# A graph layer keeps its normalised rows on chip: the first edges' rows by a 0/1 matrix on TensorE, ten places instead of twelve for rows by source

**Trace summary.** One profiled execution on the slowest core, in us unless ns is written; L12 is line 12 of the kernel. 1 busy time (PEld: TensorE's weight loads), 2 busy tenths in 40 slices (PEclk: granted clock), 3 DMA queues, 4 the chain that ended last, 5 costly groups with the idle time before them and its releaser, 6 DMA issues.

```text
span 328.9 us, 4182 instructions
## 1 busy us (share of the span) xinstructions
PE 307.1 (93%) x1381; PEld 196.9 (60%) x1381; DVE 253.9 (77%) x434; ACT 176.4 (54%) x437; POOL 157.5 (48%) x148
## 2 busy tenths in 40 slices
PE   0899999999999899999999999959988999999995
PEld 0687688755667566567675756646644555356543
DVE  4655536555999999998679898489989999898254
ACT  3864443272367664858566547545338586383202
POOL 3030048306778777778557887647787420000000
PEclk9999999999999999999999999978999999999999
DMA  7999979999999999999999999999999999999504
GB/s 264 403 383 409 387 245 316 365 411 357 362 368 414 411 408 409 410 408 410 417 410 409 410 410 408 417 411 410 410 409 410 411 406 410 406 409 409 199 0 128
DMA packets 34425, 122.06 MB, mean 371 GB/s; under 512 B 4058, under 2 KB 4570, under 8 KB 34404
## 3 DMA queue, kind: packets, MB, share of 16 engines
q0 software_dynamic: 19008, 69.21, 53.8%
q1 hardware_dynamic: 14004, 47.34, 37.2%
q10 hardware_dynamic: 1392, 5.24, 3.9%
HBM read 115.49 MB, written 6.29 MB: 370 GB/s over the span
## 4 chain that ended last, share of the span: by engine, by line
DMA 34%; PE 25%; POOL 21%; DVE 9%; issue 8%; ACT 3%; ACTq 0%; DVEq 0%
DMA Gq<-q_ho,ids 33%; PE psG L852 13%; POOL Gq L383 11%; POOL Gp L369 9%; PE psG L963 5%; DVE Gp L668 2%; PE psG L1071 2%; PE psG L1066 1%; DVE Gp L672 1%; DMA xs<-x 1%; PE psW L902 1%; ACT h L404 1%; DVE Wl L621 1%; ACT Wh L413 1%; DVE st L597 1%
## 5 line engine op out<-in xcount | busy, mean ns | idle before, releaser
L668 DVE TENSOR_TENSOR Gp<-Gp,Gq 128x1024 f32<-128x1024 f32 x65 | 79.4, 1221 | 25.2 <-DMA Gq<-q_ho,ids 22.7
L383 POOL DMA_INDIRECT Gq<-q_ho,ids x60 | 73.7, 1229 | 42.5 <-issue 14.9
L369 POOL DMA_INDIRECT Gp<-p_ho,ids x60 | 66.3, 1105 | 45.2 <-DMA p_ho<-T 24.7
L994 PE MATMUL psG<-W,hT 128*128 128x512 f32 x192 | 85.1, 594 | 0.0
L672 DVE SCALAR_TENSOR_TENSOR Gp<-Gp,wa 128x1024 f32<-128x1024 f32 x65 | 79.1, 1217 | 0.4
L478 ACT ACTIVATE RW<-ohs,ewh 128x256 fp32r<-128x256 f32 x66 | 33.2, 504 | 55.0 <-DVE ohs L659 50.8
L994 PEld LDWEIGHTS psG<-W,hT 128*128 128x128 f32 x192 | 35.6, 191 | 39.2 <-issue 38.7
L902 PE MATMUL psW<-RW,ohd 128*128 128x256 f32 x264 | 45.0, 293 | 0.1
L902 PE MATMUL psA<-RL,ohd 128*128 128x256 f32 x240 | 36.7, 298 | 4.1 <-ACT RL L488 3.5
L902 PEld LDWEIGHTS psW<-RW,ohd 128*128 128x128 f32 x264 | 36.7, 191 | 3.4 <-issue 2.9
L902 PEld LDWEIGHTS psA<-RL,ohd 128*128 128x128 f32 x240 | 31.5, 196 | 9.4 <-ACT RL L488 8.5
(11 more groups left out here) (178 smaller groups left out, 357.4 us busy)
## 6 DMA issues: line engine op xcount, KB each, us to landing
W<-weights SPq DMA_DIRECT2D x63, 512.0 KB, 7.5
Gp<-weights SPq DMA_DIRECT2D x8, 512.0 KB, 10.4
Gq<-weights SPq DMA_DIRECT2D x4, 512.0 KB, 13.0
pre_f<-weights SPq DMA_DIRECT2D x3, 512.0 KB, 8.9
xs<-x SPq DMA_DIRECT2D x2, 512.0 KB, 3.8
h_rows<-h ACTq DMA_DIRECT2D x1, 1024.0 KB, 7.0
pre_l<-weights SPq DMA_DIRECT2D x2, 512.0 KB, 8.1
p_ho<-T ACTq DMA_DIRECT2D x2, 512.0 KB, 5.4
```

The source lines that it names most:

```text
L369: nc.gpsimd.indirect_dma_start(out=Gp[:, i % NP, :], out_offset=None, in_=p_oo if t <= OO_TILES else p_ho, in_offset=bass.IndirectOffsetOn ...
L383: nc.gpsimd.indirect_dma_start(out=Gq[:, i % NQ, :], out_offset=None, in_=q_oo if t <= OO_TILES else q_ho, in_offset=bass.IndirectOffsetOn ...
L668: nc.vector.tensor_tensor(Gp[:, i % NP, :], Gp[:, i % NP, :], Gq[:, i % NQ, :], ALU.add).then_inc(s_sum, 1)
L994: last = nc.tensor.matmul(psG[:, 2 * t + half, :], hT[:, k, t * P:(t + 1) * P], W[:, s, half * HALF:(half + 1) * HALF], start=u != 1 and k ...
```

**Timings so far.**

| what | value |
|---|---|
| median of 3 runs | 330.76 us (328.76 to 331.03) |
| profiled execution, its time | 330.71 us |
| its span | 328.9 us |
| TensorE busy | 307.1 us (93%) |
| VectorE busy | 253.9 us (77%) |
| ScalarE busy | 176.4 us (54%) |
| moved by DMA | 122.06 MB, mean 371 GB/s |

**Reference program.**

```python
h = relu(layernorm(x))                                   # 256 x 1024
feat = concat([h[src], h[dst]], axis=1)                  # 8448 x 2048
e_hh = relu(feat[:128] @ W_hh + b_hh)
e_oo = relu(feat[128:768] @ W_oo + b_oo)
e_ho = relu(feat[768:] @ W_ho + b_ho)
logit = concat([e_hh, e_oo, e_ho]) @ W_a + b_a
alpha = softmax of logit over the edges of each dst
z = segment_sum(alpha * h[src], dst)
nf2 = concat([h, z], axis=1)
x = x + concat([relu(nf2[:64] @ W_hn + b_hn), relu(nf2[64:] @ W_on + b_on)])
h = relu(layernorm(x))
W = zeros(1024, 1024).at[src, dst].add(edge_weight)
x = x + h @ W.T + L1_bias
```

**Modification.** h is no longer stored, gathered and loaded back. `h` gets memory of its own and is not overwritten, and the memory for that comes from `Gp`, which has ten places instead of twelve. The ids of the first 128 edges, sources and then destinations, are loaded as a row of 256 into every partition; VectorE compares them with the node number of the partition, which gives the 0/1 matrix `chosen`. Behind the second table TensorE multiplies h by it, in 16 matmuls of 256 columns (`rows_of_first`), which gives the transposed rows without a transpose. The copies of the second table out of PSUM now precede those of these rows, and the counts of the first six tiles stand behind the first two of the 16 steps instead of ahead of them.

```diff
-NP = 12
+NP = 10
...
-        xs, h = shared(("xs", [P, NT, D], f32), ("h", [P, NT, D], f32))
-        _, hs = shared(("gp_low", [P, NP - 2, D], f32), ("hs", [P, 2, D], f32))
+        h = sb("h", [P, NT, D], f32)
+        xs, = shared(("xs", [P, NT, D], f32))
...
+            sp.dma_start(first[:, :], first_ids.broadcast_to((P, N))).then_inc(s_first, 16)
...
-            sp.wait_ge(s_hst, 16)
-            sp.wait_ge(s_used, ROWS_AT + NT)
-            sp.dma_start(rows_h, by_tile(h_rows)).then_inc(s_hr, 16)
...
-            pool.wait_ge(s_hst, 16)
-            for c in range(2):
-                nc.gpsimd.indirect_dma_start(out=hs[:, c, :], out_offset=None, in_=h_rows,
-                                             in_offset=bass.IndirectOffsetOnAxis(ap=ids[:, 0, c:c + 1], axis=0)
-                                             ).then_inc(s_hg[c], 16)
...
-            act.wait_ge(s_h, NT)
-            act.dma_start(by_tile(h_rows), h[:, :, :]).then_inc(s_hst, 16)
...
-            highs(KC + 3, KC + 4)
+            highs(KC + 3, 2 * KC)
+            evac_even(1)
             for r in range(4):
-                highs(KC + 4 + r, KC + 5 + r)
                 act.wait_ge(s_hsT, r + 1)
-                nc.scalar.copy(hsT[:, r // 2, 4 * (r % 2):4 * (r % 2) + 4, :],
-                               psB[:, r % 2, :].rearrange("p (k e) -> p k e", e=P)).then_inc(s_hsTc, 1)
-            evac_even(1)
+                nc.scalar.copy(hsT[:, 2 * r:2 * r + 2, :, :],
+                               psB[:, r % 2, :].rearrange("p (k c e) -> p k c e", c=2, e=P)).then_inc(s_hsTc, 1)
...
+            for c in range(NT):
+                nc.vector.tensor_scalar(chosen[:, c, :], first[:, :], node[:, c:c + 1], None, ALU.is_equal
+                                        ).then_inc(s_chosen, 1)
...
             for k in range(KC):
                 split_chunk(KC + k, k, True)
-                r = k
-                if r < 4:
-                    if r % 2 == 0:
-                        pe.wait_ge(s_hg[r // 2], 16)
-                    if r >= 2:
-                        pe.wait_ge(s_hsTc, r - 1)
-                    for q in range(4):
-                        kk = 4 * (r % 2) + q
-                        last = nc.tensor.transpose(psB[:, r % 2, q * P:(q + 1) * P],
-                                                   hs[:, r // 2, kk * P:(kk + 1) * P], ident[:, :])
-                    last.then_inc(s_hsT, 1)
+
+            def rows_of_first(r):
+
+                if r >= 2:
+                    pe.wait_ge(s_hsTc, r - 1)
+                for k in (2 * r, 2 * r + 1):
+                    for c in range(NT):
+                        last = nc.tensor.matmul(psB[:, r % 2, k % 2 * N:(k % 2 + 1) * N], h[:, c, k * P:(k + 1) * P],
+                                                chosen[:, c, :], start=c == 0, stop=c == NT - 1, skip_group_check=True)
+                last.then_inc(s_hsT, 1)
...
-            pe.wait_ge(s_hsTc, 4)
-            early_counts()
+            pe.wait_ge(s_chosen, NT)
+            for r in range(4):
+                rows_of_first(r)
             bias(1, everyone, 0, 1)
             for c in range(2):
                 for k in range(KC):
                     n = c * KC + k
+                    if n < KC and n % 2 == 0:
+                        pe.wait_ge(s_hsTc, n // 2 + 1)
...
+                    if n == 1:
+                        pe.wait_ge(s_hsTc, 4)
+                        early_counts()
-                    i = n - 2
+                    i = n - 3
                     if 0 <= i < len(EARLY):
                         count(i, EARLY[i:i + 1])
...
-                    ins = nc.tensor.matmul(whole(psW)[:, k * NH:(k + 1) * NH], rows_h[:, j, k * P:(k + 1) * P],
+                    ins = nc.tensor.matmul(whole(psW)[:, k * NH:(k + 1) * NH], h[:, j, k * P:(k + 1) * P],
```

More of the change, by code:

```diff
@@ L67 @@
 LAST_SLOT = [(FREED + n) % NP for n in range(2 * (KC - LAST_TOP))]
-ROWS_AT = FREED + len(LAST_SLOT)
-ROW_SLOT = ROWS_AT % NP
-HN_AT = ROWS_AT + NT
+HN_AT = FREED + len(LAST_SLOT)
 HN_IN_GP = 4
@@ L88 @@
 assert FREED_Q % NQ + 3 <= NQ
-assert ROW_SLOT + NT <= NP
 def uses_before(q):
@@ L97, in uses_before, with gnn_block @@
     return gone + PRE + 1 if gone < TOPS else TOPS + PRE + (gone - TOPS) // 2 + 1
-def gnn_block(nc, x, edge_ids, edge_w, weights, bias_rows, w_a, b_a, l1_bias, out):
+def gnn_block(nc, x, edge_ids, first_ids, edge_w, weights, bias_rows, w_a, b_a, l1_bias, out):
     f32, f32r, bf16, i32 = mybir.dt.float32, mybir.dt.float32r, mybir.dt.bfloat16, mybir.dt.int32
@@ L104, in gnn_block @@
     AX = mybir.AxisListType
-    h_rows = nc.dram_tensor("h_rows", (N, D), f32, kind="Internal").ap()
     p_ho = nc.dram_tensor("p_ho", (N, D), f32, kind="Internal").ap()
@@ L122, in shared @@
                 return [part.enter_context(nc.sbuf_tensor(*m)) for m in makes]
-        _, hsT = shared(("t_low", [P, 2, NT, D], f32), ("hsT", [P, 2, KC, P], f32))
+        _, hsT = shared(("t_low", [P, 2, NT, D], f32), ("hsT", [P, KC, 2, P], f32))
         x1, AT, Wd, h2, h2T = shared(("x1", [P, NT, D], f32), ("AT", [P, NT, N], f32), ("Wd", [P, NT, N], f32),
@@ L150, in gnn_block @@
         hn_w += [W[:, (TOPS + 2 * LAST_TOP + n) % WSLOTS, :] for n in range(KC - HN_IN_GP)]
-        rows_h = Gp[:, ROW_SLOT:ROW_SLOT + NT, :]
         brep = Gp[:, BREP_SLOT, :]
@@ L163, in gnn_block @@
         iota = sb("iota", [P, N], f32)
+        first = sb("first", [P, N], i32)
+        node = sb("node", [P, NT], f32)
         zero = sb("zero", [P, HALF], bf16)
@@ L192, in gnn_block @@
         A = sb("A", [P, NT, N], f32)
+        chosen = A
         den = sb("den", [P, NT], f32)
@@ L216, in gnn_block @@
         s_idf = sem("ids_as_float")
-        s_hst, s_hg = sem("h_stored"), [sem("hsrc_in"), sem("hdst_in")]
+        s_first, s_chosen = sem("first_ids_in"), sem("first_rows_chosen")
         s_tab = [sem("p_ho_stored"), sem("q_ho_stored"), sem("p_oo_stored"), sem("q_oo_stored")]
@@ L243, in gnn_block @@
         s_cm, s_fewc = sem("counts_guarded"), sem("few_counted")
-        s_hn, s_hr = [sem(f"hn_weights_in{k}") for k in range(KC)], sem("rows_again")
+        s_hn = [sem(f"hn_weights_in{k}") for k in range(KC)]
         s_top = [sem(f"last_top_in{n}") for n in range(len(LAST_SLOT))]
@@ L340, in _ @@
                            allow_small_or_imprecise_dtypes=True)
+            nc.gpsimd.iota(node[:, :], pattern=[[P, NT]], base=0, channel_multiplier=1,
+                           allow_small_or_imprecise_dtypes=True)
             pool.wait_ge(s_pool, 3)
@@ L362, in p_rows @@
                     pool.wait_ge(s_tab[0], 32)
-                    pool.wait_ge(s_hT, 4)
-                elif i == NP - 2:
-                    pool.wait_ge(s_hsT, 4)
+                    pool.wait_ge(s_h, NT)
                 t = GATHERED[i]
@@ L630, in _ @@
                 low(q)
+            dve.wait_ge(s_first, 16)
+            dve.wait_ge(s_const, 1)
+            for c in range(NT):
+                nc.vector.tensor_scalar(chosen[:, c, :], first[:, :], node[:, c:c + 1], None, ALU.is_equal
+                                        ).then_inc(s_chosen, 1)
             dve.wait_ge(s_bh, 2)
@@ L962, in _ @@
                     for half in range(2):
-                        last = nc.tensor.matmul(psG[:, half, :], hsT[:, c, k, :], rows[:, half * HALF:(half + 1) * HALF],
+                        last = nc.tensor.matmul(psG[:, half, :], hsT[:, k, c, :], rows[:, half * HALF:(half + 1) * HALF],
                                                 start=False, stop=c == 1 and k == KC - 1, skip_group_check=True)
                     last.then_inc(s_wused, 1)
-                    i = n - 2
+                    if n == 1:
+                        pe.wait_ge(s_hsTc, 4)
+                        early_counts()
+                    i = n - 3
                     if 0 <= i < len(EARLY):
@@ L1111, in _ @@
             pe.wait_ge(s_evac, 16)
-            pe.wait_ge(s_hr, 16)
             for k in range(KC - 1):
@@ L1155 @@
         "edge_ids": np.ascontiguousarray(np.stack([cols(a["src"]), cols(a["dst"])], axis=2)),
+        "first_ids": np.ascontiguousarray(np.concatenate([a["src"][:128], a["dst"][:128]]).reshape(1, -1)),
         "edge_w": np.ascontiguousarray(cols(a["edge_weight"])),
```

**Forecast.** TensorE was taken to bound up to about 84 us, transfers after; saturation 4.5 us later plus 2.6 us for two gathers, 7 at most, cut to 5 for the earlier q table, gave 335.8 us, range 329.5 to 340.

**Outcome.** Change in run time: +2.1%.

| | before | after |
|---|---|---|
| median of 10 runs | 329.15 us (326.85 to 331.03) | 336.18 us (334.68 to 339.93) |
| ratio to before | | 1.0211, 95% interval 1.0174 to 1.0249 |
| span of the profiled execution | 328.9 us | 336.3 us |
| moved by DMA | 122.06 MB | 119.04 MB |
| TensorE busy | 307.1 us | 315.0 us |

The changed kernel moves 3 MB less and takes 7.0 us longer.

What follows compares the result with a forecast made beforehand.

Steps and rivals of the forecast that it cites:

- The removed 3.1 MB: Store of h, two gathers of its rows, load back: 7.7 us at 410 GB/s, claimed to bring nothing where they fall.
- The 16 added matmuls: On TensorE, 16 plain float32 matmuls of 256 columns at 0.43 us each add 6.9 us.
- The 16 removed transposes: On TensorE, 0.47 us per four, 1.9 us saved in all; net 5.0 us, then saturation some 4.5 us later.
- one of its steps for the first edges: TensorE's step ending at 84.39 us frees a slot for a q gather; until then the chain of waits runs through TensorE.
- The transfers are never free from 84 us on: After the step ending at 84.39 us the DMA engines are never free; 410 GB/s from 110 to 200 us.
- Two gathers of 0.5 MB more in the saturated stretch: With ten places, two gathers fetched early before join the saturated stretch: 2.6 us at 410 GB/s.
- The sum is 7: Later saturation, some 4.5 us, and the two gathers, 2.6 us, make 7 us at most.
- The credit of 2 us: The q table is stored about 2 us earlier, which should give some back, so a loss of 5 us is taken.
- The strongest way to the other side: Freed 2.1 MB let table and gathers go ahead, removed bytes count in full: about 326 us; faster by over 1%: 0.14.

**Why the prediction was right, and the steps of it that failed.**

The forecast was 335.8 us and a loss of 5; the measured median is 336.18, 7.0 us or 2.1% above before. That the two times nearly meet is in part luck: the forecast started from 330.8 us before, the median of three runs, and the median of ten is 329.15. The start was 1.6 us too high and the loss 2 us too small. The mechanism was right in the main. The main cause is that the transfers, which run at 410 GB/s from 110 us to the last gathers in either kernel, enter that stretch further behind. By 110 us the changed kernel had moved 2.4 MB less of what both kernels need, 5.9 us at that rate, and the last sum of gathered rows started 5.5 us later. Two parts of the change make this, and each was measured alone in the kernel before: ten places for rows by source instead of twelve took 333.94 us against 329.3, and 5.2 us of additional TensorE work behind the second table took 333.46. Both together took 337.62 against 329.55.

- *The removed 3.1 MB bring nothing, since they did not move where the transfers bind.* Right in the main. With the store of h and the two gathers of its rows put back into the changed kernel it took 337.74 us, ratio 1.0223 against 1.0211 without them; the 5.1 us that these bytes take at 410 GB/s lie outside the interval. A gain of up to some 3 us is not excluded. The load back in the tail was not tried alone; from the last sum to the end the kernel before, which has it, takes 35.8 us, and the changed one, with TensorE kept busy there so that its clock stayed at full, 35.8 too.
- *The 16 added matmuls take 6.9 us.* Right: 32 instructions, 6.91 us. With half of them left out, 3.45 us by the same rows, the changed kernel took 332.85 us instead of 336.18; the interval of that run (1.0076 to 1.0225) still holds the changed kernel's ratio.
- *The 16 removed transposes give 1.9 us back, so the steps that free the q places move by 4.5.* Nearly: the step ahead of the eighth gather ended 4.8 us later, 89.19 against 84.39.
- *In the kernel before, TensorE bounds until one of its steps for the first edges, which ends at 84.39 us, frees a place for a gather from the q table, so the saturated stretch starts later by as much as that step moves.* This step failed in part. The gather that started at 84.44 us, right behind that step, was the seventh, whose place was free since 82.2; the eighth, which waits for the step, was issued at 86.10. All eight had followed each other at 0.3 us from 75.90 on, when the q table was stored. So the step had 1.7 us of slack, and the eighth gather was issued 3.4 us later, not 4.8.
- *The transfers are never free from 84 us on.* Nearly: from 80 to 90 us the DMA share before was 0.97, but at 350 GB/s; the 410 are reached at about 96 us.
- *Two gathers of 0.5 MB more in the saturated stretch, 2.6 us.* Right for the last sum, 2.5 us later with ten places alone. The timed runs gave 4.5 us, with 2.7 to 6.3 as the interval, and that profiled execution was 4.2 us longer: its tail had 1.7 more, with the granted clock at 0.50 behind 2.34 us of idle time on TensorE. The forecast had nothing for the tail.
- *The sum is 7, and the earlier q table gives 2 of it back.* The credit of 2 us failed. The first gathers by destination were issued 2.4 us earlier (1.8 to 4.1 in the four profiles that have the change in them), but the fifth waited 4.66 us for TensorE, so the gain ended in idle transfers: 170 GB/s from 80 to 90 us where 350 had been. The median shows 7.0, the sum without the credit. The terms do not add up that way in the profile, though: 3.4 for the eighth gather and 2.6 for the places make 6.0, the last sum came 5.5 us later, and the tail had 1.8 more at the lower clock. In the medians, what fills the 1.5 us between the last sum's 5.5 and the 7.0 stays open: with TensorE kept busy in that idle time the tail took 35.8 us in the profile, but the median was 336.36.

The strongest way to the other side was that the removed bytes let the table's gathers go ahead and count in full. They did go ahead, and met a limit that no transfer could lift.

**What to carry to other kernels.**

Bytes that are taken out can be worth their full time only where the transfers have no slack afterwards; ask of the saturated stretch how many bytes are still owed when it begins, and count what the change does to that number. Here a megabyte of prefetch places, and the moment at which another engine frees the next places, each cost some 4 us, and 3 MB less of traffic gave no time back that these runs could measure. A table that lands earlier is worth nothing if the next place is freed later: before giving credit for it, look for the next wait in the same queue. And when a chain of waits puts a gather behind a step, look up in the program whether that gather waits for that step: the two may only have met in time.

**What the runs showed of the hardware that was not expected.**

In the profiled execution of the changed kernel the granted clock fell to 0.50 (1.2 GHz) from about 300 us, after TensorE had been idle for 1.86 us. TensorE's timeline there, after:

```profile
300.07 2.02 PE L893 MATMUL psA<-RL,ohd 128*128 128x256 f32 x8 [1.86 <-ACT RL L475]
...
303.66 3.58 PE L1013 MATMUL psG<-Gp,hT 128*128 128x512 f32 x4
```

and the same product before:

```profile
297.70 1.88 PE L1016 MATMUL psG<-Gp,hT 128*128 128x512 f32 x4
```

At that level its four instructions took 3.58 us instead of 1.88. With ten places alone in the kernel before, the clock was at 0.50 behind 2.34 us of idle time. With TensorE kept busy in the idle time the clock stayed at 1.00. The Trainium skill, page "TensorE: Matmul & The Clock Gate", Part 1, says that activity releases the throttle and that idle time brings the lower clock. The traces agree. Not every thin stretch did it: with ten places and the additional work in the kernel before, TensorE was busy for only 1.31 of 2 us from 300 us and for 0.96 of the next 2, in idle times of 0.63 and 1.04 us, and the clock stayed at 1.00.

```profile
300.00:302.00 2.00, 1.31 (x8) 0.67 (x6) 1.90 (x2) 1.81 (x6) 0.00 (x0) 1.00 1.02 410
302.00:304.00 2.00, 0.96 (x7) 0.75 (x8) 1.97 (x4) 1.71 (x5) 0.00 (x0) 1.00 1.03 412
```

The second pair of TensorE's matmuls for the first table, in the changed kernel and then in the one with TensorE kept busy in the tail, whose program is the same up to there:

```profile
14.59 1.05 PE L844 MATMUL psG<-Wl,hTh 128*128 128x512 f32 x2
```

```profile
13.91 0.62 PE L844 MATMUL psG<-Wl,hTh 128*128 128x512 f32 x2
```

The first 60 of these instructions took 15.44 us in the one and 13.89 in the other, while the granted clock of the rows is 1.00 in both. The Trainium skill, page "TensorE: Matmul & The Clock Gate", Part 1, calls the number of slow matmuls at a kernel's start run-variable. Here it is: some eight in the one execution, none in the other. So the profiles of two kernels can differ by 1.6 us in a part that is the same program in both, and readings such as the 2.4 us of the table and the 4.8 us of the step are to be taken with that.

A fall of the clock in one profile is not yet a cost of the change: it was 1.8 us in that execution, and taking it away moved no median.
